# Padding the 1/Z selector of an attention kernel with zero rows, from 40 to 120 rows

### What is the reference?

```python
q = heads(hidden_states @ W_q)                       # 2 x 2048 tokens, 640 channels, 20 heads of 32
probs_t = softmax(q @ k_t * scale)                   # 73 text tokens; 1/Z is the softmax's divisor
text_out = probs_t @ v_t
fused = q @ k_ip * scale + SEM_SCALE * sem           # 4 image tokens
probs_ip = softmax(fused) * spatial_mask
out = text_out + probs_ip @ v_ip
return out @ W_out + b_out + hidden_states
```

### What does the change do?

The selector gets 120 rows; its rows 40 to 119 are zero, and the matmul that uses it reads all 120 rows of `wT_hi`. GpSimd fills the whole selector with zeros once, in the setup, before it copies the 40 rows. Nothing else differs.

```diff
-        zsel = sb("zsel", [A_IP, KC, P], F32R)
+        zsel = sb("zsel", [A_ROWS, KC, P], F32R)
...
-        CONSTS = IDENT + B + 1 + 3 + (1 + 4) + (1 + 4 * B) + (1 + 2 + NIP + 1)
+        CONSTS = IDENT + B + 1 + 3 + (1 + 4) + (1 + 4 * B) + (1 + 2 + NIP + 2)
...
-                nc.tensor.matmul(out[:, 0:TOK], zsel[:, c, :], wT_hi[0:A_IP, :], start=True, stop=True)
+                nc.tensor.matmul(out[:, 0:TOK], zsel[:, c, :], wT_hi[:, :], start=True, stop=True)
                 three(out[:, TOK:2 * TOK], ipv_hi[tb][:, cols], ipv_lo[tb][:, cols], wT_hi[:, :], wT_lo[:, :], True, True)\
                     .then_inc(s["spread_done"], 1)
...
-            plink(pool.tensor_copy(zsel[:, :, :], own_head[0:A_IP, :, :]))
+            plink(pool.memset(zsel[:, :, :].bitcast(F32), 0.0))
+            plink(pool.tensor_copy(zsel[0:A_IP, :, :], own_head[0:A_IP, :, :]))
```

### Where does the old version spend its time?

How to read it: one execution, slowest core, us unless ns; L and a number is a source line. 1 busy time by engine, 2 the same in 40 slices (tenths; PEclk the granted TensorE clock), 3 DMA queues, 4 the chain that set the end, 5 groups by cost and what they waited for, 6 DMA issues and landing times.

```text
span 817.8 us, 17016 instructions
## 1 busy us (share of the span) xinstructions
PE 765.7 (94%) x5700; PEld 591.2 (72%) x5700; DVE 529.4 (65%) x1287; ACT 343.2 (42%) x827; POOL 210.2 (26%) x205
## 2 busy tenths in 40 slices
PE   6895999999999999999999999999999999996976
PEld 6784657777868686868787786869686868763566
DVE  3533577686867767676767676767667676766452
ACT  2321555344454436253535454454536253542310
POOL 7310314041323223131404131322323130322100
PEclk9896969999999999999999999999999999995587
DMA  9888363536383836445454547373735545352020
GB/s 366 307 116 171 45 119 43 89 87 76 96 98 96 98 96 80 114 58 109 74 92 92 70 112 83 96 98 96 94 101 72 123 52 99 75 68 64 1 65 33
DMA packets 52352, 80.22 MB, mean 98 GB/s; under 512 B 7000, under 2 KB 39000, under 8 KB 51424
## 3 DMA queue, kind: packets, MB, share of 16 engines
q1 hardware_dynamic: 52320, 79.80, 50.5%
HBM read 36.07 MB, written 10.49 MB: 57 GB/s over the span
## 4 chain that ended last, share of the span: by engine, by line
PE 74%; DVE 14%; issue 6%; DMA 4%; ACT 1%; DVEq 1%; SPq 0%; POOL 0%
PE bank L344 18%; PE bank L346 14%; PE bank L345 14%; PE bank L467 5%; PE bank L481 4%; PE bank L511 3%; PE bank L448 3%; PE bank L428 3%; DMA w_tmp<-Wk_ip_dram 3%; PE bank L430 2%; PE bank L429 2%; DVE prod L869 2%; DVE att_lo L793 2%; DMA stack<-mT 1%; PE bank L542 1%
## 5 line engine op out<-in xcount | busy, mean ns | idle before, releaser
L1146 POOL TENSOR_TENSOR e_lo<-expT,e_hi 73x512 fp32r<-73x512 f32 x138 | 177.2, 1284 | 516.5 <-ACT e_hi L620 499.1
L670 ACT ACTIVATE expT<-bank 73x512 f32<-73x512 f32 x160 | 94.0, 587 | 138.5 <-PE bank L448 83.9
L869 DVE TENSOR_TENSOR prod<-bank,expT 78x512 f32<-78x512 f32 x160 | 109.5, 684 | 63.6 <-PE bank L346 63.4
L344 PE MATMUL bank<-att_hi,wo_lo 128*128 128x256 f32 x400 | 116.9, 292 | 2.4 <-DVE att_lo L793 2.4
L344 PE MATMUL bank<-x_hi,wq_lo 128*128 128x256 f32 x400 | 115.8, 290 | 0.5 <-DVE q_lo L793 0.5
L345 PE MATMUL bank<-x_lo,wq_hi 128*128 128x256 f32 x400 | 114.6, 286 | 0.0
L346 PE MATMUL bank<-x_hi,wq_hi 128*128 128x256 f32 x400 | 114.4, 286 | 0.0
L346 PE MATMUL bank<-att_hi,wo_hi 128*128 128x256 f32 x400 | 113.9, 285 | 0.0
L345 PE MATMUL bank<-att_lo,wo_hi 128*128 128x256 f32 x400 | 113.8, 284 | 0.0
L620 ACT ACTIVATE e_hi<-expT 73x512 fp32r<-73x512 f32 x160 | 100.4, 627 | 3.2
L344 PEld LDWEIGHTS bank<-att_hi,wo_lo 128*128 128x128 f32 x400 | 77.3, 193 | 11.2 <-issue 5.9
(11 more groups left out here) (137 smaller groups left out, 1329.0 us busy)
## 6 DMA issues: line engine op xcount, KB each, us to landing
stack<-q_hi SPq DMA_DIRECT2D x32, 384.0 KB
x_in<-xT_dram SPq DMA_DIRECT2D x17, 640.0 KB, 5.0
y<-xT_dram SPq DMA_DIRECT2D x16, 640.0 KB, 4.5
yT_dram<-y SPq DMA_DIRECT2D x16, 640.0 KB, 4.1
stack<-q_hi SPq DMA_DIRECT2D x32, 256.0 KB
stack<-q_lo SPq DMA_DIRECT2D x16, 384.0 KB
stack<-q_lo SPq DMA_DIRECT2D x16, 256.0 KB
w_tmp<-Wk_dram SPq DMA_DIRECT2D x2, 1280.0 KB, 9.7
```

What stands on the lines that cost most here:

```text
L344: nc.tensor.matmul(out, w_lo, v_hi, start=start, stop=False)
L670: act.activation(expT[0:T, p % RING, :, :], st_ps[p % 2][0:T, :].rearrange("p (a s) -> p a s", a=2), ACT.Exp, scale=SCALE).then_inc(s["exp ...
L869: dve.tensor_tensor(prod[:, p % 2, :, :], gram_ps[0:UROWS, :].rearrange("p (a s) -> p a s", a=2), expT[0:UROWS, p % RING, :, :], ALU.mult) ...
L1146: pool.tensor_tensor(e_lo[:, p % EBUF, :, :], expT[0:T, p % RING, :, :], e_hi[:, p % EBUF, :, :].bitcast(F32), ALU.subtract).then_inc(s[f" ...
```

### How long did it take before?

| | before |
|---|---|
| time, median of 3 runs (lowest to highest) | 818.56 us (816.81 to 818.57) |
| the profiled execution's span | 817.8 us |
| PE (matmuls) busy | 765.7 us, 94% |
| PEld (weight loads) busy | 591.2 us, 72% |
| DVE (VectorE) busy | 529.4 us, 65% |
| ACT (ScalarE) / POOL (GpSimd) busy | 343.2 us, 42% / 210.2 us, 26% |
| PE's share of the chain that ended last | 74% (DVE 14%) |
| granted PE clock, 110 to 400 us | 0.99 of full speed |
| the matmul with `zsel` (L511) | 80 times, 0.382 us each (median) |

### What was expected?

The prediction took TensorE to bound the kernel where the change acts: 818.6 us minus 26 us of spread-chunk savings plus 5 us given back at VectorE is 797.6, rounded to 797 us, between 791 and 808.

### Did it help?

The edit cost 1.0% of the run time.

| | before | after |
|---|---|---|
| time, median of 5 runs (lowest to highest) | 817.56 us (816.47 to 818.57) | 824.99 us (823.03 to 830.11) |
| ratio, 95% interval | | 1.0102 [1.0078, 1.0126] |
| the profiled execution's span | 817.8 us | 822.6 us |
| PE busy | 765.7 us | 762.5 us |
| the matmul with `zsel` (L511), start to next start | 0.31 us | 0.12 us |

The kernel became 1% slower. The timeline of TensorE after the change, the stretch that answers to the earlier trace rows: start us, duration us, instruction.

What follows compares the result with a forecast made beforehand.

Steps and rivals of the forecast that it cites:

- TensorE bounds the kernel where the change acts: Between 110 and 400 us TensorE is busy 284.8 of 290 us, VectorE 207, so its savings are nearly all kernel time.
- The local cost and its cause: In a spread chunk, going from tall tile to short and back costs 0.38 us: 0.86 us should become 0.48.
- the prediction's way to a smaller gain: Selector matmul: extra time belongs to the single-matmul group in a new bank half; near 818 us, 0.06 for within 0.3%.
- The average of 0.33 us per chunk: Mean spread-chunk saving, below 0.38 because some chunks follow 32-column matmuls whose tile change stays; 5 x 16 x 0.33 = 26 us.
- What a faster TensorE gives back at VectorE: Where the last chunks are rescaled, TensorE arrives sooner at its wait for VectorE's products: 0.3 us per group, 5 us lost.
- The step that failed: The give-back at TensorE's wait for VectorE's products, entered as 0.3 us of time per group, 5 us in the sum.
- The prediction's own way to a slower kernel: Over some 650 bound us, 120 active rows and fewer gaps lower the clock to 0.95: about 825 us; slower, chance 0.03.

### Why was the prediction wrong?

- **TensorE bounds the kernel where the change acts.** Right: with the change in place and TensorE's longer wait filled by useless matmuls, so that the clock held, the kernel took 796.4 us, 21 us less than before, out of a saving on TensorE alone.
- **The local cost and its cause.** Right. The prediction read 0.38 us per chunk as the price of going from a tall tile to a short one and back. A chunk (the four matmuls that spread 1/Z and the image values over 128 channels) went from 0.86 to 0.48 us. With a 40-row matmul of only 32 columns put back in, it took 0.87 us; with a selector of 64 rows the distance to the next start stayed at 0.31 us, with 72 rows it was 0.12 us. So the cost goes with the height of the tile and not, as the prediction's way to a smaller gain had it, with the single-matmul group in a new bank half, which is there with 72 rows too. The average of 0.33 us per chunk was right as well: a group at full clock became 1.2 us shorter although its wait grew by 0.40 us, which is 0.32 us for each of its five chunks. The Trainium skill states under "TensorEngine Tiling (Array Packing)", Tiling Modes, that changing the tiling mode drains TensorE, and that one mode has row tiles of 64; the extra time with 40 and 64 rows, and its absence with 72, agree with that.
- **What a faster TensorE gives back at VectorE.** Right in kind: it arrives earlier at a product that VectorE delivers late. The prediction took off 0.3 us per group; the wait grew by 0.40 us, from 0.25 to 0.65.
- **The step that failed: this wait was counted as time alone.** It also cost TensorE its clock, and that is the main cause of the kernel becoming 1% slower (817.6 to 825.0 us). Before, the granted clock was 1.00 from 120 to 700 us; after, it was 0.94, with falls to 0.50 that begin just behind this wait (at about 364 us in the group whose wait ended at 364.22), behind ten of the 13 waits. Filling the wait with useless matmuls that take the same time brought the clock back to 1.00 and the time from 825.0 to 796.4 us: the lost clock costs 28.6 us, more than the whole saving. The forecast of 797 us (its sum, 797.6, was rounded down) is what the change gives with the clock held.
- **The cause works in the other direction too.** With the old 40-row selector, one more VectorE operation of 0.34 us ahead of the product brought the wait from 0.25 to 0.58 us, and the kernel took 834.8 us instead of 817.8 (832.2 without the longest of four runs), 14 to 17 us for 5 us of waiting. The clock between 120 and 700 us was 0.96 in the trace, which is of the longest run; in the other three the mean over the whole run was below that of every run of the kernel before too.
- **The prediction's own way to a slower kernel had the wrong reason, the right price by luck, and too small a chance.** It priced a lower clock at 825 us and gave slower 3 in 100. But it blamed 120 active rows and denser work. With the product ahead of VectorE's other work TensorE was denser still, with the same 120 rows, and the clock was 1.00 at 784.0 us. With a short matmul put back ahead of each tall selector matmul and the 120 rows kept, the clock was 1.00 as well (819.3 us). The clock was lost to too little work, not to too much: useless matmuls in the idle time gave it back. The Trainium skill states in "TensorE: Matmul & The Clock Gate", Part 1, that the reduced clock is the default and activity releases it, and under "A second HAM failure mode" that short idle times between groups of matmuls can make the clock swing. The runs here agree, with 0.65 us of idle time at this place in each group of about 44 us.

Open is what exactly the chip counts. The length of the wait alone does not decide: in the kernel before TensorE also waits 0.55 us for ScalarE in ten groups, behind a run of tall matmuls with 256 columns, and the clock stays at 1.00; and of the 13 waits of 0.65 us after the change three brought no fall. The wait that matters stands behind a stretch with many matmuls of 32 output columns; that this stretch makes the difference is not shown, as no run changed it. The changes of tile that the padding removed were no useful work either, and the clock held with them.

### What carries over to other kernels?

When a change makes TensorE faster ahead of a wait for another engine, price the wait twice: the time that it grows by, and the full clock that TensorE may lose behind it. Here the wait grew by 0.40 us a group, 6 us over 14 groups, and the clock lost behind it cost 28.6 us. It was repaired by having VectorE make the awaited product before work that is not needed so soon, which turned 825.0 us into 784.0. A matmul of 40 or 64 rows among ones of 120 rows cost two changes of tile, 0.38 us together; with 72 rows or more, the rest of them zeros, they were gone.

### What did the runs show that I had not expected?

- A clock that is at 1.00 for some 600 us can be close to falling. A wait of 0.25 us once per group left it alone, waits of 0.58 and 0.65 us at the same place brought falls to 0.50, behind seven and ten of 13 such waits. In one group the fall lasted from about 364 to 375 us, and from 368 on TensorE was busy all the time.
- Five useless matmuls of 128x128 on 256 columns in each of 14 groups made the changed kernel 28.6 us faster.
- Times spread more when the clock falls: the changed kernel ran between 823.0 and 830.1 us and the one with 72 rows between 824.6 and 834.6, against 816.9 to 820.2 with 64 rows, where the clock held.
